# Moving two VectorE steps to ScalarE, reordering VectorE's last part of a slot, and spreading GpSimd's indirect DMAs

**Profiler page.** How to read it: one execution, slowest core, us unless ns; L and a number is a source line. 1 busy time by engine, 2 the same in 40 slices (tenths; PEclk the granted TensorE clock), 3 DMA queues, 4 the chain that set the end, 5 groups by cost and what they waited for, 6 DMA issues and landing times. The chain is left out here.

```text
span 1895.4 us, 40743 instructions
## 1 busy us (share of the span) xinstructions
PE 1613.3 (85%) x15384; PEld 1172.5 (62%) x15384; DVE 1336.2 (70%) x3476; ACT 574.2 (30%) x1060; POOL 779.0 (41%) x991
## 2 busy tenths in 40 slices
PE   3499999998889999998989988899899989898254
PEld 1267766666657666676667666676666766676143
DVE  6578787876886767867787768867787668865321
ACT  3323242431333232332324223232323323232121
POOL 3445545344353435434363344434453442633200
PEclk8699988998898988989789888889898888898555
DMA  6000011101010011100110010100101010100100
GB/s 188 20 13 29 23 41 20 30 18 44 10 35 21 19 35 18 38 18 16 35 35 24 12 41 13 34 19 20 39 16 34 18 34 17 32 13 12 20 11 3
DMA packets 66014, 52.89 MB, mean 28 GB/s; under 512 B 32400, under 2 KB 59680, under 8 KB 65824
## 3 DMA queue, kind: packets, MB, share of 16 engines
q1 hardware_dynamic: 40608, 43.77, 7.5%
q0 software_dynamic: 25216, 6.49, 2.1%
HBM read 32.13 MB, written 17.87 MB: 26 GB/s over the span
## 5 line engine op out<-in xcount | busy, mean ns | idle before, releaser
L551 POOL TENSOR_TENSOR rs<-ve,nhalf 128x1 f32<-128x1 f32 x256 | 155.9, 615 | 758.0 <-DVE ve L1390 707.0
L895 PEld LDWEIGHTS ps<-v_aug,stage 128*128 128x128 f32 x2048 | 271.8, 215 | 0.4
L895 PE MATMUL ps<-v_aug,stage 128*128 128x33 f32 x2048 | 271.7, 294 | 0.0
L739 PE MATMUL ps<-Whl,zT 128*128 128x512 f16 x512 | 210.3, 411 | 10.0 <-ACT zT L1141 10.0
L741 PE MATMUL ps<-Whl,zT 128*128 128x512 f16 x512 | 207.4, 405 | 0.0
L742 PE MATMUL ps<-Whl,zT 128*128 128x512 f16 x512 | 205.0, 400 | 0.0
L1153 ACT ACTIVATE qk_e<-qk_e,w_max 128x512 f32<-128x512 f32 x128 | 92.2, 720 | 352.0 <-DVE qk_e L1436 316.5
L797 PE MATMUL ps<-qkt 32*128 32x128 f32 x2048 | 157.5, 291 | 10.8 <-DVE stage L1550 10.5
L797 PEld LDWEIGHTS ps<-qkt 32*128 32x128 f32 x2048 | 132.2, 193 | 34.9 <-issue 16.5
L789 PE MATMUL ps<-Wo_s,ogT 128*128 128x256 f32 x512 | 142.9, 428 | 0.7 <-ACT ogT L1164 0.7
L1428 DVE TENSOR_REDUCE qk_max<-ps 128x16 f32<-128x512 f32 x128 | 88.0, 688 | 71.7 <-PE ps L749 69.9
(11 more groups left out here) (317 smaller groups left out, 3430.8 us busy)
## 6 DMA issues: line engine op xcount, KB each, us to landing
xt<-in_L_attn_x_dram SPq DMA_DIRECT2D x64, 128.0 KB, 2.2
out_dram<-ob SPq DMA_DIRECT2D x64, 128.0 KB, 1.7
x_rows<-x SPq DMA_DIRECT2D x64, 128.0 KB, 3.1
mod_b<-mod_rows SPq DMA_DIRECT2D x8, 640.0 KB, 4.7
mod_f<-mod_rows SPq DMA_DIRECT2D x8, 384.0 KB, 5.2
Wf<-in_L_ffn_w_dram SPq DMA_DIRECT2D x2, 1024.0 KB, 10.8
mod_a<-mod_rows SPq DMA_DIRECT2D x8, 256.0 KB, 3.6
big<-in_L_wmod_dram SPq DMA_DIRECT2D x1, 1536.0 KB
```

Of the source, the lines that this page charges most:

```text
L551: pool.tensor_tensor(dst, src, nhalf[0:dst.shape[0], :], ALU.pow).then_inc(done, 1)
L739: pe.matmul(ps[:, bank, :], zT[:, i % 2, 0, c, :], Whl[:, 0, c, nn], start=(first and c == 0), stop=False)
L895: mm = pe.matmul(ps_sums[:, g // 2, 4 * (g % 2) + r, :], probs[:, r, g, :], v_aug[:, 4 * r + g, :], start=False, stop=True, skip_group_che ...
```

**Old kernel.**

- time, median of 3 runs (lowest, highest): 1890.68 us (1885.41, 1907.33)
- profiled execution, its own time: 1897.12 us
- its span in the trace: 1895.4 us
- TensorE matmul busy: 1613.3 us (85%)
- VectorE busy: 1336.2 us (70%)
- GpSimd busy: 779.0 us (41%)
- ScalarE busy: 574.2 us (30%)
- mean granted TensorE clock: 0.857 of full speed

**Reference program.**

```python
h = layernorm(x) * (1 + ca) + sa
x = x + ga * attn(h)        # inside: vp = ln(h) @ W_in; q = softmax(ln(h) @ Wq + bq); k = softmax(ln(h) @ Wk + bk)
                            # k = (1-smear)*k + smear*k_prev; o = tril(q k^T * decay) normalised @ v
                            # ln(silu(p) * o @ W_out)
h = layernorm(x) * (1 + cb) + sb
x = x + gb * ffn(h)         # router top-k, gather of 127 rows, attention with rope, gelu MLP, scatter back
```

**Modification.** The copy of k' transposed (ksT) goes from VectorE to ScalarE. z = (h - mean) * rstd goes from VectorE to ScalarE as an activation with scale rstd and bias -mean * rstd; GpSimd makes that bias with two more operations (z_scale). In VectorE's last part of a slot o_n stands before tail_h and tail_i. On GpSimd ob stands after og, xb after the next hook, two of the three gathers move to hook 12, and the wait for the scatter moves from GpSimd's end of the batch to VectorE, right before the index tiles are written again. The first scatter count is covered by a small load at the start.

```diff
 gpsimd:
+            pool.dma_start(pos_i[0:K, :], pos_rows[0:K, :]).then_inc(s["scattered"], 16)
+            clink(pool.memset(minus[:], -1.0))
...
+            def z_scale(t):
+                pool.wait_ge(var2, t + 1)
+                after(pool, z_ready, t)
+                step(pool.tensor_tensor(z_shift[:], mv[:, 1, 0:1], minus[:], ALU.mult))
+                link(pool.tensor_tensor(rs[:, 1:2], ve[:, 1:2], nhalf[:], ALU.pow))
+                pool.tensor_tensor(z_shift[:], z_shift[:], rs[:, 1:2], ALU.mult).then_inc(rstd2, 1)
...
                 hook(4 * i)
+                hook(4 * i + 1)
                 if tail:
...
                     pool.tensor_tensor(xb[:], xt[:, (i - 1) % NT, :], mod_b[:, 1, :], ALU.add).then_inc(xb_ready, 1)
-                hook(4 * i + 1)
...
                 if ahead:
-                    power(rs[:, 1:2], ve[:, 1:2], var2, t + 4, rstd2)
+                    z_scale(t + 3)
                     z_low(t + 3)
-                if tail:
-                    pool.wait_ge(h2_ready, t)
...
-                    link(pool.tensor_tensor(ob[:, (i - 1) % 2, :], h2[:], mod_b[:, 4, :], ALU.mult))
-                    pool.tensor_tensor(ob[:, (i - 1) % 2, :], ob[:, (i - 1) % 2, :], x1[:, (i - 1) % 4, :],
-                                       ALU.add).then_inc(ob_ready, 1)
...
                                    gate[:].rearrange("p (r g e) -> p g r e", g=G, r=4), ALU.mult).then_inc(og_ready, 1)
+                if tail:
+                    pool.wait_ge(h2_ready, t)
...
+                    link(pool.tensor_tensor(ob[:, (i - 1) % 2, :], h2[:], mod_b[:, 4, :], ALU.mult))
+                    pool.tensor_tensor(ob[:, (i - 1) % 2, :], ob[:, (i - 1) % 2, :], x1[:, (i - 1) % 4, :],
+                                       ALU.add).then_inc(ob_ready, 1)
                 hook(4 * i + 2)
-                if i == NT - 1 and not first:
-                    pool.wait_ge(pool_const, 1)
-                    pool.wait_ge(s["scattered"], b * 16)
...
+            def gathers_mask(b):      # gathers of pos_i and mrow, out of gathers(b)
...
+                if part == "index2":
+                    gathers_mask(b)
 scalar:
             def z_high(t):
+                act.wait_ge(rstd2, t + 1)
+                after(act, zl_ready, t)
+                act.activation(z[:], hbuf[:], ACT.Identity, bias=z_shift[:, 0:1], scale=rs[:, 1:2]
+                               ).then_inc(z_ready, 1)
...
                 act.activation(qT, ps[:, 2, :].rearrange("p (g t) -> p g t", g=G), ACT.Copy).then_inc(qT_ready, 1)
+                act.wait_ge(kT_psum, t + 1)
+                after(act, kb_psum, t)
+                act.activation(ksT, ps[:, 3, :].rearrange("p (g t) -> p g t", g=G), ACT.Copy).then_inc(ks_ready, 1)
 vector:
                 dve.wait_ge(rstd1, b * NT + i + 1)
+                after(dve, z_ready, b * NT + i)
...
-            def ln_2d():
+            def ln_2d(t):
+                after(dve, rstd2, t)
                 aggregate(1, 3, var2)
-            def ln_3(b, i):
...
-                dve.tensor_scalar(z[:], hbuf[:], mv[:, 1, 0:1], rs[:, 1:2], ALU.subtract, ALU.mult
-                                  ).then_inc(z_ready, 1)
...
-                dve.tensor_copy(ksT, ps[:, 3, :].rearrange("p (g t) -> p g t", g=G)).then_inc(ks_ready, 1)
...
-                if ahead:
-                    ln_3(b3, i3)
-                if tail:
-                    sync()
-                    tail_h(b1, i1)
...
-                if tail:
-                    tail_i(b1, i1)
...
                                    ALU.mult).then_inc(o_n_ready, 1)
+                if tail:
+                    tail_h(b1, i1)
+                    tail_i(b1, i1)
                 hook(4 * i + 2)
...
                     dve.wait_ge(s["idx_psum"], b + 1)
+                    dve.wait_ge(s["scattered"], (b + 1) * 16)
...
-PART_AT = {..., 10: ["index"], 13: ["gathered"], ...}
+PART_AT = {..., 10: ["index"], 12: ["index2"], 13: ["gathered"], ...}
```

More of the change, by code:

```diff
@@ L193, in adaln_kernel @@
         rs = sb("rs", [P, 8])
+        z_shift = sb("z_shift", [P, 1])
+        minus = sb("minus", [P, 1])
         hbuf = sb("hbuf", [P, D])
@@ L350, in adaln_kernel @@
         setup_links = sem("setup_links")
-        DVE_LINKS, POOL_LINKS, ACT_LINKS = 144, 21, 1
+        DVE_LINKS, POOL_LINKS, ACT_LINKS = 144, 37, 1
         FDVE_LINKS, FPOOL_LINKS = 54, 0
@@ L476, in _ @@
                 sp.wait_ge(out_stored[i % 4], fourth(B - 1, i))
-            sp.wait_ge(s["scattered"], 16 * B)
+            sp.wait_ge(s["scattered"], 16 * (B + 1))
         @block.gpsimd
@@ L590, in slot_work @@
                 if ahead:
-                    power(rs[:, 1:2], ve[:, 1:2], var2, t + 4, rstd2)
+                    z_scale(t + 3)
                     z_low(t + 3)
-                if tail:
-                    pool.wait_ge(h2_ready, t)
-                    if i >= 3 or not first:
-                        pool.wait_ge(out_stored[(i - 3) % 4], fourth(b, i - 3) if i >= 3 else fourth(b - 1, i - 3 + NT))
-                    link(pool.tensor_tensor(ob[:, (i - 1) % 2, :], h2[:], mod_b[:, 4, :], ALU.mult))
-                    pool.tensor_tensor(ob[:, (i - 1) % 2, :], ob[:, (i - 1) % 2, :], x1[:, (i - 1) % 4, :],
-                                       ALU.add).then_inc(ob_ready, 1)
                 pool.wait_ge(pool_const, 1)
@@ L623, in slot_work @@
                                    gate[:].rearrange("p (r g e) -> p g r e", g=G, r=4), ALU.mult).then_inc(og_ready, 1)
+                if tail:
+                    pool.wait_ge(h2_ready, t)
+                    if i >= 3 or not first:
+                        pool.wait_ge(out_stored[(i - 3) % 4], fourth(b, i - 3) if i >= 3 else fourth(b - 1, i - 3 + NT))
+                    link(pool.tensor_tensor(ob[:, (i - 1) % 2, :], h2[:], mod_b[:, 4, :], ALU.mult))
+                    pool.tensor_tensor(ob[:, (i - 1) % 2, :], ob[:, (i - 1) % 2, :], x1[:, (i - 1) % 4, :],
+                                       ALU.add).then_inc(ob_ready, 1)
                 hook(4 * i + 2)
-                if i == NT - 1 and not first:
-                    pool.wait_ge(pool_const, 1)
-                    pool.wait_ge(s["scattered"], b * 16)
             def gathers(b):
@@ L636, in gathers @@
                 pool.wait_ge(s["idx_ready"], b + 1)
+                pool.indirect_dma_start(x1s[0:K, :], None, x1_rows,
+                                        bass.IndirectOffsetOnAxis(ap=idx_x[0:K, :], axis=0)
+                                        ).then_inc(s["x1s_loaded"], 16)
+            def gathers_mask(b):
                 off = bass.IndirectOffsetOnAxis
-                pool.indirect_dma_start(x1s[0:K, :], None, x1_rows, off(ap=idx_x[0:K, :], axis=0)
-                                        ).then_inc(s["x1s_loaded"], 16)
                 pool.indirect_dma_start(pos_i[0:K, :], None, pos_rows, off(ap=idx_m[0:K, :], axis=0)
@@ L676, in _ @@
                 power(rs[:, 0:1], ve[:, 0:1], var1, t + 1, rstd1)
-                power(rs[:, 1:2], ve[:, 1:2], var2, t + 1, rstd2)
+                z_scale(t)
                 after(pool, zT_psum, t)
@@ L1413, in ln_2c @@
                 step(dve.bn_stats(bn1[:, 3, :], hbuf[:]))
-            def ln_2d():
+            def ln_2d(t):
+                after(dve, rstd2, t)
                 aggregate(1, 3, var2)
-            def ln_3(b, i):
-                t = b * NT + i
-                dve.wait_ge(rstd2, t + 1)
-                after(dve, zl_ready, t)
-                dve.tensor_scalar(z[:], hbuf[:], mv[:, 1, 0:1], rs[:, 1:2], ALU.subtract, ALU.mult
-                                  ).then_inc(z_ready, 1)
             def softmax_a(t, n):
@@ L1525, in slot_work @@
                 b3, i3 = (b, i + 3) if i < NT - 3 else (b + 1, i + 3 - NT)
-                dve.wait_ge(kT_psum, t + 1)
-                after(dve, scores_b, t)
-                after(dve, kb_psum, t)
-                dve.tensor_copy(ksT, ps[:, 3, :].rearrange("p (g t) -> p g t", g=G)).then_inc(ks_ready, 1)
                 if i > 0:
@@ L1582, in slot_work @@
                     sync()
-                    ln_2d()
+                    ln_2d(b3 * NT + i3)
                 if tail:
@@ L1616, in ffn @@
                 if part == "wf":
+                    sync()
                     fl(dve.tensor_scalar(wf[:], w_all[:], rb_col[:, 0:1], None, ALU.add))
@@ L1811, in _ @@
                 sync()
-                ln_2d()
-                ln_3(0, i)
+                ln_2d(i)
             for n in (1, 0):
@@ L1853 @@
 PART_AT = {3: ["wf"], 4: ["wbc"], 5: ["rank0"], 6: ["rank1"], 7: ["least"], 8: ["thr"], 9: ["place"], 10: ["index"],
-           13: ["gathered"], 14: ["norm"], 15: ["hn"], 16: ["hnT"], 17: ["qkv"], 18: ["rope"], 19: ["mask"],
+           12: ["index2"], 13: ["gathered"], 14: ["norm"], 15: ["hn"], 16: ["hnT"], 17: ["qkv"], 18: ["rope"], 19: ["mask"],
            20: ["mask_sel", "scores0"], 21: ["scores1"], 22: ["probs0"], 23: ["probs1"], 24: ["values"],
```

**Effect.** Change in run time: -2.6%.

| | before | after |
|---|---|---|
| time, median of 4 runs each (lowest, highest) | 1894.34 us (1885.41, 1907.33) | 1845.13 us (1843.45, 1847.64) |
| profiled execution, its own time / its span | 1897.12 / 1895.4 us | 1843.45 / 1841.4 us |
| TensorE matmul busy | 1613.3 us | 1589.9 us |
| span less TensorE busy | 282.1 us | 251.5 us |
| VectorE / ScalarE / GpSimd busy | 1336.2 / 574.2 / 779.0 us | 1285.6 / 647.5 / 801.2 us |

The ratio is 0.9735, 95% interval 0.9696 to 0.9774. Of the 54.0 us between the two spans, 30.6 us are time in which TensorE stood, and 23.4 us are the same 15384 matmuls taking less time.

The account below looks back on a forecast made before the run. The prediction took TensorE, busy for 85% of the span, as the bound in most slots, so only its waits could be regained. 35 (v_dec) + 21 (o_n) - 12 (added) = about 44 us off, so 1847 us, range 1815 to 1880.

Parts of the forecast that it names:

- The term that was too small: TensorE's waits for v_dec, 35.4 us in 13 waits: nearly all 35 us expected to go.
- a better clock as a possible extra: TensorE's clock after fewer stalls: could add to the gain, size not counted.
- The step that failed: TensorE's waits for o_n, 21.6 us in 9: over 2 us less per slot on VectorE should remove most.
- The term for what is added, 12 us: Added GpSimd and ScalarE work: nothing in the loop, some 4 us at the start, some 8 us for chains ending next.
- The rival, ScalarE waiting for GpSimd's longer chain on TensorE's path, 1920 us: ScalarE's next-slot copies and exponentials: half a microsecond in each of 64 slots, about 1920 us; slower given 0.08.

**Why the time came out as forecast, and which reasons did not hold.**

The time came out where it was forecast (1847 us forecast, 1845.13 measured), but that is in part luck: two errors of the sum cancelled. The forecast had 35 us from TensorE's waits for v_dec, 21 us from its waits for o_n, and 12 us lost to what is added. The indirect DMA changes alone gave 72.7 us, and the rest of the change, counted as a gain of 9, cost about 20 us.

**What made it faster.** The main cause is that GpSimd no longer waits for the scatter (the indirect DMA that writes the feed-forward block's rows back) to land at the end of each batch; that wait stood ahead of v_dec, a product that GpSimd makes in every slot and TensorE needs. With that one wait put back, the changed kernel took 1904.03 us, against 1845.13 changed and 1894.34 before. With the indirect DMA changes alone (the wait, and two of three gathers a slot part later) the kernel before took 1824.93 us, 72.7 us less than the kernel before beside it.

**The term that was too small.** The forecast counted only TensorE's waits for v_dec, 35.4 us; it named a better clock as a possible extra and counted nothing for it. The waits did go, all of them. But behind each stall the granted clock fell to 0.50, and 40 matmuls behind one stall took 9.01 us instead of 4.82. Putting the scatter's wait back added 29.3 us of standing and 30.5 us of matmul time to the span (one profiled execution of each kernel, as in all such figures here). So the stall cost about twice its wait. The splitting of the gathers is the smaller part: with the gathers together again the changed kernel took 1857.65 us, 12.5 us more, with intervals that overlap. A part of the scatter's cost was also at the very end, where the last batch's router waited behind it: TensorE's wait there fell from 12.4 to 5.7 us.

**The step that failed.** The forecast said that a shorter way to o_n on VectorE would take off most of TensorE's 21.6 us of waiting for it. The wait did fall, to 0.7 us, but the time was not gained. With the DMA changes undone and everything else as changed, the wait for o_n was 2.0 us, yet TensorE stood for 279.7 us against 282.1 before: its waits for v_dec grew from 35.4 to 42.5 us, and those for thr, the router's threshold from VectorE, from 14.1 to 24.6 us. Its matmuls took 16.4 us more, at a mean granted clock of 0.850 against 0.857. That kernel took 1922.36 us, ratio 1.0137 (1.0035 to 1.0240) to before: the VectorE, ScalarE and order part of the change is by itself a loss, of 7 to 46 us by that interval. On top of the DMA changes it costs about 20 us (1824.93 to 1845.13). In the changed kernel TensorE's waits for hn, the normalised rows of the feed-forward block, grew as well, from 25.9 to 44.4 us. That is not VectorE's own work: VectorE there waits 21.3 us (5.6 before) for a power that GpSimd makes. It takes the moved gathers and the rest together: with the gathers together again TensorE waits 20.7 us for hn, and with the DMA changes alone 27.0.

**The term for what is added, 12 us.** It named the start and chains that end next. The start cost nothing that shows: TensorE's first product with v_dec begins at 91.3 us of the span, against 91.4 before, and GpSimd's two added steps took 0.19 and 0.20 us where 0.6 us each was assumed. What was missed is that the new order puts tail_h and tail_i, the two VectorE steps moved behind o_n, beside GpSimd's og, which o_n releases. In the kernel with the DMA changes and that order, but ksT and z still on VectorE, the two VectorE steps took 131.6 us instead of 60.7, and the time was 1879.33 us, 54.4 us above the DMA changes alone. In the changed kernel, with ksT and z on ScalarE, they take 80.2 us; with the order put back there they take 58.3 us, and the time hardly moved (1850.98 us). So the meeting as the cost of the order is read from these durations in the first of these kernels; no run took it away without taking back the order, and in the changed kernel taking back the order gained nothing, so there it is not shown to cost anything.

**The rival, ScalarE waiting for GpSimd's longer chain on TensorE's path, 1920 us.** It was not what was measured, and no row shows it in TensorE's waits. Yet the steps moved to ScalarE are no gain either. With them and the DMA changes, in the old order, the kernel took 1850.98 us (ratio 0.966 to 0.990) against 1824.93 (0.9531 to 0.9671) without them; the intervals just meet. In that kernel VectorE waits longer for TensorE (175.7 us ahead of the softmax's maxima, 59.8 without the moves): the time it was spared became idle time, and hn waits 18.1 us for GpSimd's power (6.4 without). TensorE stands as long as without the moves (259.5 and 262.0 us, the latter in the longest run of that kernel), but its matmuls take 14.6 us more. The waits for hn are one place where the clock is low: in the changed kernel seven of them took 3.35 to 4.33 us, each with some 10 us at a granted clock of 0.50 around it. No run took these waits away alone, so why the moved steps cost clock stays open, as does whether the two differ.

**What to carry to other kernels.**

Price a stall of TensorE by its wait and by the slower matmuls in the half-clock stretch that follows it in the trace; here the second cost as much as the first (30.5 and 29.3 us). Taking a step off an engine that is behind helps only if that engine's next result is not the next thing waited for: look at what TensorE needs after the wait that goes. Before moving a two-input VectorE step behind an operation that releases GpSimd, look at what GpSimd starts there.

**What the runs showed of the hardware.**

A wait of 2.81 us of a TensorE that had been busy at a granted clock of 1.00 was followed by stretches at 0.50 although it was busy again (892 to 904 us of the kernel before). The clock fell without a stall too: 0.73 in a stretch of 4 us of the changed kernel with TensorE busy throughout. The scatter of 127 rows took GpSimd 2.6 us to issue, and the landing kept it idle 8.26 us more. A VectorE step of 0.43 us took 1.38 us beside a GpSimd step of 1.45 us. Runs of one kernel spread more where the DMA changes stood alone (1811.05 to 1839.35 us) than in the changed kernel (1843.45 to 1847.64), and the time goes with the granted clock: 1811.05 us at 0.885, 1839.35 at 0.879.
